# Attention and channel filter: sum and difference of x's two channel tiles, fp32 theta and phi in two column groups, theta's second high copy by DMA

**Profiler page.** How to read it: one execution, slowest core, us unless ns; L and a number is a source line. 1 busy time by engine, 2 the same in 40 slices (tenths; PEclk the granted TensorE clock), 3 DMA queues, 4 the chain that set the end, 5 groups by cost and what they waited for, 6 DMA issues and landing times.

```text
span 271.3 us, 4464 instructions
## 1 busy us (share of the span) xinstructions
PE 265.4 (98%) x1196; PEld 211.8 (78%) x1196; DVE 245.9 (91%) x456; ACT 243.2 (90%) x533; POOL 149.6 (55%) x79
## 2 busy tenths in 40 slices
PE   7999999999999999999999999999999999999994
PEld 3576778888888888888888888888887888888873
DVE  4998999999999999999999999999999999999953
ACT  4999999999999999998999999999999989998772
POOL 1585747574565747546673764667466475745100
PEclk9999999999999999999999999999999999999999
DMA  7978085582847657284673828467283855317044
GB/s 198 270 208 212 23 234 169 175 223 81 193 142 225 180 170 182 88 218 149 203 201 144 180 79 246 157 197 206 98 182 124 234 169 172 77 71 178 1 157 155
DMA packets 17380, 44.57 MB, mean 164 GB/s; under 512 B 2654, under 2 KB 3578, under 8 KB 16122
## 3 DMA queue, kind: packets, MB, share of 16 engines
q1 hardware_dynamic: 16682, 44.00, 56.4%
q10 hardware_dynamic: 688, 0.46, 0.5%
HBM read 17.45 MB, written 16.78 MB: 126 GB/s over the span
## 4 chain that ended last, share of the span: by engine, by line
PE 94%; DVE 2%; DMA 2%; ACT 0%; issue 0%; SPq 0%
PE psY L1009 10%; PE psY L988 8%; PE psY L990 7%; PE psY L989 7%; PE psV L1128 6%; PE psY L1112 6%; PE psY L1128 5%; PE psV L1112 5%; PE psV L988 3%; PE psV L990 3%; PE psV L989 3%; PE psX L1066 3%; PE psV L1096 3%; PE psV L1133 3%; PE psZ L1066 3%; PE psY L1118 3%
## 5 line engine op out<-in xcount | busy, mean ns | idle before, releaser
L457 POOL TENSOR_TENSOR prob_lo<-prob,prob_hi 128x1024 fp32r<-128x1024 f32 x30 | 72.1, 2404 | 59.7 <-ACT prob L537 32.5
L450 POOL TENSOR_TENSOR x_lo<-x_raw,x_hi 128x1024 fp32r<-128x1024 f32 x30 | 72.0, 2399 | 35.5 <-ACT x_hi L504 34.0
L504 ACT CAST x_hi<-x_raw 128x1024 fp32r<-128x1024 f32 x30 | 31.5, 1052 | 6.8 <-PE psY L1096 5.2
L526 ACT ACTIVATE psX<-psX,neg_max 128x256 f32<-128x256 f32 x60 | 26.7, 445 | 3.0 <-DVE neg_max L777 3.0
L526 ACT ACTIVATE psZ<-psZ,neg_max 128x256 f32<-128x256 f32 x60 | 27.4, 468 | 0.0
L709 DVE TENSOR_TENSOR thetaphi<-psY,thetaphi_rest 64x512 f32<-64x512 f32 x30 | 20.5, 682 | 3.8 <-ACT thetaphi_rest L508 3.1
L988 PE MATMUL psY<-x_hi,g_hi_w 128*128 128x512 f32 x56 | 22.2, 396 | 0.0
L990 PE MATMUL psY<-x_hi,g_lo_w 128*128 128x512 f32 x56 | 22.0, 393 | 0.0
L989 PE MATMUL psY<-x_lo,g_hi_w 128*128 128x512 f32 x56 | 22.0, 392 | 0.0
L715 DVE TENSOR_TENSOR theta_aug<-thetaphi,theta_aug 32x512 fp32r<-32x512 f32 x30 | 20.5, 683 | 0.9
L702 DVE TENSOR_REDUCE phi_pool<-thetaphi 32x128 f32<-32x512 f32 x30 | 20.2, 674 | 1.0
(11 more groups left out here) (189 smaller groups left out, 766.1 us busy)
## 6 DMA issues: line engine op xcount, KB each, us to landing
x_raw<-x SPq DMA_DIRECT2D x30, 512.0 KB, 5.1
out<-y SPq DMA_DIRECT2D x15, 1024.0 KB, 4.0
x_edge<-x_hi SPq DMA_DIRECT2D x64, 104.0 KB
x_edge<-x_lo SPq DMA_DIRECT2D x32, 104.0 KB
x_raw<-x SPq DMA_DIRECT2D x4, 256.0 KB, 4.5
out<-y SPq DMA_DIRECT2D x3, 256.0 KB, 2.1
band_rev<-ring SPq DMA_DIRECT2D x2, 128.0 KB, 6.9
out<-y ACTq DMA_DIRECT2D x1, 256.0 KB, 2.6
```

What stands on the lines that cost most here:

```text
L450: nc.gpsimd.tensor_tensor(x_lo[:, par, :, cols], x_raw[:, par, :, cols], x_hi[:, par, :, cols].bitcast(F32), ALU.subtract).then_inc(x_lo_r ...
L457: nc.gpsimd.tensor_tensor(prob_lo[:, h], prob[:, h], prob_hi[:, h].bitcast(F32), ALU.subtract).then_inc(prob_lo_ready, 1)
L504: nc.scalar.copy(x_hi[:, par, :, cols], x_raw[:, par, :, cols]).then_inc(x_hi_ready[h], 1)
L526: last = nc.scalar.activation(tiles[:, t, :], tiles[:, t, :], ACT.Exp, bias=neg_max[:, col:col + 1], accum_out=exp_sum[:, col:col + 1])
```

**Timings so far.**

| | before |
|---|---|
| time, median of 3 runs | 273.08 us (272.87 to 273.18) |
| span of the profiled execution | 271.3 us |
| TensorE (PE) busy | 265.4 us, 98% |
| VectorE (DVE) busy | 245.9 us, 91% |
| ScalarE (ACT) busy | 243.2 us, 90% |
| GpSimd (POOL) busy | 149.6 us, 55% |
| granted TensorE clock | 9 tenths or more in all 40 slices |
| HBM read and written | 17.45 and 16.78 MB |

**Task.**

```python
theta = einsum('bchw,kc->bkhw', x, theta_w)           # 32 channels, transposed to (n, k)
phi   = pool2(einsum('bchw,kc->bkhw', x, phi_w))      # 32 channels, 2x2 max pool, 256 positions
beta  = softmax(einsum('bnk,bkm->bnm', theta, phi))   # 1024 x 256
g     = pool2(einsum('bchw,kc->bkhw', x, g_w))        # 128 channels
o_in  = einsum('bcm,bnm->bcn', g, beta)
v     = gamma * einsum('bchw,kc->bkhw', o_in, o_w) + x
tpl   = circular 256 x 256 Toeplitz matrix of a symmetric 27-tap filter, zero in the middle
out   = v + einsum('fc,bchw->bfhw', tpl, v)
```

**Change tried.** The filter matrix is circular with symmetric taps, so its four 128 x 128 blocks are A, B, B, A. With s = x0 + x1 and d = x0 - x1 the filter becomes (A + B) s and (A - B) d, and the two output tiles are half the sum and half the difference of these. From the third image on:

- GpSimd writes `x_mix` (s and d); `x_hi` and `x_lo` are the split of it. The weights of theta, phi, g, the band and w2 get mixed counterparts.
- `filter_x` has three matmuls instead of four; the edge DMAs are gone.
- Theta and phi are fp32 matmuls of `x_mix`, with the first half of the positions on output partitions 0 to 63 and the second on 64 to 127 of one PSUM bank, in turn. They were fp32r with high and low weights side by side, followed by a copy (`take_thetaphi_rest`) and a sum (`sum_thetaphi`), which are gone.
- Theta's second high copy is an SBUF to SBUF DMA on the sync queue; it was two ScalarE copies. The two high copies of phi go from VectorE to ScalarE.
- VectorE writes `y` with a sum and a difference after ScalarE has halved the difference (`halve_difference`), and for the second half also the sum (`halve_sum`).

```diff
+            def mix_x(i, par, h):
+                cols = slice(h * HALF, (h + 1) * HALF)
+                pool.wait_ge(x_loaded[h][par], 16 * (i + par))
+                if not (is_number(i) and (i, par) == (1, 0)):
+                    pool.wait_ge(mixed_thetaphi_done, from_third(2, *preceding(i, par), 2))
+                    pool.wait_ge(x_lo_ready[h], from_second(1, *preceding(i, par), 1))
+                nc.gpsimd.tensor_tensor(x_mix[:, 0, cols], x_raw[:, par, 0, cols], x_raw[:, par, 1, cols], ALU.add)
+                nc.gpsimd.tensor_tensor(x_mix[:, 1, cols], x_raw[:, par, 0, cols], x_raw[:, par, 1, cols],
+                                        ALU.subtract).then_inc(x_mixed[h], 1)
...
+            def copy_theta(i, par):
+                sp.wait_ge(theta_hi_ready, upto(2, i, par, 2))
+                sp.dma_start(theta_aug[K:2 * K, par, :].bitcast(F32), theta_aug[0:K, par, :].bitcast(F32)).then_inc(theta_transferred, 16)
...
+            def mixed_theta_phi(i, par):
+                if is_number(i) and (i, par) == (1, 0):
+                    pe.wait_ge(proj_mix_ready, 1)
+                pe.wait_ge(o_in_lo_ready[1], upto(1, i, par, -1))
+                for t in range(CT):
+                    for h in range(2):
+                        pe.wait_ge(x_mixed[h], from_third(1, i, par, 1))
+                        last = nc.tensor.matmul(mixed_thetaphi(h), proj_mix[:, t, 0:2 * K], x_mix[:, t, h * HALF:(h + 1) * HALF],
+                                                start=t == 0, stop=t == CT - 1)
...
+                if is_mixed(i):
+                    last = three(out_bank(i, par, h, f), (band_mix_hi[:, f, :], band_mix_lo[:, f, :]), x_parts(par, f, h), True, False)
+                    last.then_inc(x_used[h], 1)
+                    return
```

The order of the work of one image on ScalarE:

```diff
-                gT_high(i, par)
-                probabilities_high(i, par, 0)
                 if has_next(i, par):
                     theta_high(ni, npar, 0)
+                    theta_high(ni, npar, 1)
+                probabilities_high(i, par, 0)
                 probabilities(i, par, 0)
                 if has_next(i, par):
-                    take_thetaphi_rest(ni, npar, 1)
+                    split_phi_high(ni, npar)
                 probabilities_high(i, par, 1)
...
-                for h in range(2):
-                    theta_copy(ni, npar, h)
                 if has_next_but_one(i, par):
                     x_high(i + 1, par, 0)
                 o_in_high(i, par, 0)
-                for h in range(2):
-                    exp_sums(ni, npar, h)
+                exp_sums(ni, npar, 0)
+                halve_difference(i, par, 0)
+                exp_sums(ni, npar, 1)
                 ln_sums(ni, npar)
                 if has_next_but_one(i, par):
                     x_high(i + 1, par, 1)
-                for f in (1, 0):
-                    out_of_psum(i, par, 1, f)
-                if has_next_but_one(i, par):
-                    take_thetaphi_rest(i + 1, par, 0)
+                halve_difference(i, par, 1)
+                halve_sum(i, par)
+                gT_high(ni, npar)
```

And on VectorE:

```diff
-                sum_thetaphi(ni, npar, 0)
+                gT_low(i, par)
                 pool_phi(ni, npar, 0)
-                gT_low(i, par)
+                pool_phi(ni, npar, 1)
...
                 theta_low(ni, npar, 0)
+                theta_low(ni, npar, 1)
+                split_phi(ni, npar)
                 pool_g(ni, npar, 0)
-                sum_thetaphi(ni, npar, 1)
-                pool_phi(ni, npar, 1)
-                split_phi(ni, npar)
-                theta_low(ni, npar, 1)
+                if is_mixed(i) and not (is_number(i) and (i, par) == (1, 0)):
+                    unmix_out(*preceding(i, par), 1)
                 pool_g(ni, npar, 1)
                 maxima(ni, npar, 0)
                 o_in_low(i, par, 0)
                 maxima(ni, npar, 1)
-                out_of_psum(i, par, 0, 1)
                 o_in_high(i, par, 1)
-                out_of_psum(i, par, 0, 0)
                 o_in_low(i, par, 1)
+                unmix_out(i, par, 0)
                 shifts(ni, npar)
```

More of the change, by code:

```diff
@@ L88, in attention_then_channel_filter @@
         idle_operand = sb("idle_operand", [P, HALF], F32R)
+        proj_half = sb("proj_half", [P, CT, 2 * K + CG])
+        proj_mix = sb("proj_mix", [P, CT, 2 * K + CG])
+        g_mix_hi = sb("g_mix_hi", [P, CT, CG], F32R)
+        g_mix_lo = sb("g_mix_lo", [P, CT, CG], F32R)
+        band_mix = sb("band_mix", [P, CT, P])
+        band_mix_hi = sb("band_mix_hi", [P, CT, P], F32R)
+        band_mix_lo = sb("band_mix_lo", [P, CT, P], F32R)
+        o_mix = sb("o_mix", [P, CT, P])
+        w2_mix_hi = sb("w2_mix_hi", [P, CT, P], F32R)
+        w2_mix_lo = sb("w2_mix_lo", [P, CT, P], F32R)
         x_raw = sb("x_raw", [P, 2, CT, HW])
+        x_mix = sb("x_mix", [P, CT, HW])
         x_hi = sb("x_hi", [P, 2, CT, HW], F32R)
@@ L156, in attention_then_channel_filter @@
         phi_ones_ready = sem("phi_ones_ready")
+        proj_half_ready = sem("proj_half_ready")
+        proj_mix_ready = sem("proj_mix_ready")
+        g_mix_hi_ready = sem("g_mix_hi_ready")
+        g_mix_ready = sem("g_mix_ready")
+        band_mix_ready = sem("band_mix_ready")
+        band_mix_hi_ready = sem("band_mix_hi_ready")
+        band_mix_split = sem("band_mix_split")
+        o_mix_ready = sem("o_mix_ready")
+        w2_mix_done = sem("w2_mix_done")
+        w2_mix_hi_ready = sem("w2_mix_hi_ready")
+        w2_mix_split = sem("w2_mix_split")
         x0_loaded = [[sem("x0_loaded00"), sem("x0_loaded01")], [sem("x0_loaded10"), sem("x0_loaded11")]]
@@ L230, in from_second, with from_third, is_mixed @@
             return upto(per_image, i, par, within) - per_image
+        def from_third(per_image, i, par, within):
+            return upto(per_image, i, par, within) - 2 * per_image
+        def is_mixed(i):
+            return not (is_number(i) and i == 0)
         def following(i, par):
@@ L241, in over_images @@
             image(0, 1)
-            with engine.Fori(1, PAIRS - 1) as i:
+            image(1, 0)
+            image(1, 1)
+            with engine.Fori(2, PAIRS - 1) as i:
                 image(i, 0)
@@ L358, in store @@
             def store(i, par):
-                for h in range(2):
-                    for f in range(CT):
-                        sp.wait_ge(out_evacuated[h][f], upto(1, i, par, 1))
+                if is_mixed(i):
+                    sp.wait_ge(y_unmixed, from_third(2, i, par, 2))
+                else:
+                    for h in range(2):
+                        for f in range(CT):
+                            sp.wait_ge(out_evacuated[h][f], upto(1, i, par, 1))
                 sp.dma_start(out_v[2 * i + par], y[:, par]).then_inc(y_stored[par], 16)
+            def copy_theta(i, par):
+                sp.wait_ge(theta_hi_ready, upto(2, i, par, 2))
+                sp.dma_start(theta_aug[K:2 * K, par, :].bitcast(F32), theta_aug[0:K, par, :].bitcast(F32)).then_inc(theta_transferred, 16)
             def image(i, par):
@@ new lines, in o_mixes @@
+            def o_mixes():
+                pool.wait_ge(o_loaded, 16)
+                for f, op in enumerate((ALU.add, ALU.subtract)):
+                    last = nc.gpsimd.tensor_tensor(o_mix[:, f, :], o_sb[:, 0, :], o_sb[:, 1, :], op)
+                last.then_inc(o_mix_ready, 1)
+            def mix_x(i, par, h):
[7 more added lines that the diff above has]
+                                        ALU.subtract).then_inc(x_mixed[h], 1)
@@ L473, in _ @@
             prob_low(0, 0, 0)
+            mix_x(1, 0, 0)
             prob_low(0, 0, 1)
+            mix_x(1, 0, 1)
             x_low(1, 0, 0)
+            o_mixes()
+            band_mixes()
             x_low(1, 0, 1)
@@ L480, in image @@
                     return
+                if has_next_but_one(i, par) and not is_second(i, par):
+                    mix_x(i + 1, par, 0)
                 if has_next(i, par):
-                    for h in range(2):
-                        pool.wait_ge(theta_lo_ready, upto(2, *following(i, par), h + 1))
-                        prob_low(i, par, h)
+                    prob_low(i, par, 0)
+                    if is_second(i, par):
+                        mix_x(i + 1, par, 0)
+                    prob_low(i, par, 1)
                 if has_next_but_one(i, par):
+                    mix_x(i + 1, par, 1)
                     for h in range(2):
@@ L510, in theta_high @@
             def theta_high(i, par, h):
-                act.wait_ge(thetaphi_summed, from_second(2, i, par, h + 1))
-                nc.scalar.copy(theta_aug[0:K, par, h * HALF:(h + 1) * HALF], thetaphi[0:K, h, :]).then_inc(theta_hi_ready, 1)
+                if is_mixed(i):
+                    act.wait_ge(mixed_thetaphi_done, from_third(2, i, par, h + 1))
+                    theta = mixed_thetaphi(h)[0:K, :]
+                else:
+                    act.wait_ge(thetaphi_summed, from_second(2, i, par, h + 1))
```

(90 more changed lines are left out.)

132 lines of the change are left out of this document (93 added, 39 removed).

**Estimate beforehand.** TensorE, busy 98% of the span, was taken as the bound. 14 x 0.93 = 13.0 us saved, less 2.8 us for the maxima-to-shift-row chain and about 1 us for start and end, gave 273.1 - 9.2 = 263.9, say 264 us; range 258.5 to 272.

**Outcome.** The kernel now needs 23.0% more time.

| | before | changed kernel |
|---|---|---|
| time, median | 273.05 us (4 runs) | 336.1 us (4 runs, 334.66 to 336.88) |
| ratio, 95% interval | | 1.2302, 1.227 to 1.2334 |
| span of the profiled execution | 271.3 us | 334.9 us |

What follows compares the result with a forecast made beforehand.

Steps and rivals of the forecast that it cites:

- engine times added one by one: Per mixed image, each engine's operations were summed separately: VectorE net about 0.9 us less, ScalarE about 1 us less, GpSimd 14.4 us.
- 0.6 to 0.7 us each: VectorE, per mixed image: price of each operation lost (two sums, two phi copies, two output copies) and of four unmixing operations gained.
- 14.4 us of a 15.1 us period, tight, but their inputs come early enough: GpSimd, per image: four half-size operations, about 4.8 us, on top of four of 2.4 us, would still fit the period.
- VectorE's net gain of 0.9 us an image: VectorE, per mixed image: six operations dropped against four unmixing operations added, net about 0.9 us less work.
- ScalarE's estimate: ScalarE, per mixed image: it was to lose about 1 us of work.
- The start, put at 1 us with the end: Start and end of the kernel: extra weights at the start and two-step unmixing at the end add about 1 us.
- The saving on TensorE, 0.93 us a period: TensorE, filter of each mixed image: four edge matmuls of 0.23 us removed, 13.0 us saved over 14 images.
- the chain of maxima and shift rows: Maxima through exponentials to shift rows: a 0.59 us copy between exponential groups, mostly offset, costs 0.2 us per image.
- The fp32 column groups, my strongest way to the slower side: TensorE, theta and phi: without overlap, 26 us added against 13 saved, about 287 us; slower overall was given 0.18.

**Why the prediction was wrong.**

I had forecast 264 us, with a range of 258.5 to 272; the kernel took 336.1 us.

**The main cause.** In the changed kernel, VectorE's operations with two inputs in SBUF meet GpSimd operations and stand until these end. The sum and difference of the second half took 1874 ns instead of 0.68 us (26 times), and phi's low part 2052 ns instead of 415 ns (15 times). Both lie on the path by which TensorE gets its PSUM banks back. With the same work and order on GpSimd, but one SBUF input for each of these operations (sum and difference left out, max pools in their place), the kernel took 277.56 us. So 58.5 of the 63 us were this contention, the waits and the lower clock that followed from it included. The Trainium skill, in "SBUF — State Buffer", section "Who interferes with whom", says that a VectorE instruction with two SBUF inputs contends with a GpSimd instruction that reads SBUF, and that the later of the two stands until the other has finished. The traces agree: phi's low part began at 163.06 inside a GpSimd operation and ended 0.27 us behind its end. With one input from PSUM, in the kernel that took 277.56 us, it took 0.41 us although the same GpSimd operation (prob_lo) was running.

**The step that failed: engine times added one by one.** I priced the new VectorE operations at "0.6 to 0.7 us each" and GpSimd at "14.4 us of a 15.1 us period, tight, but their inputs come early enough". The durations are right for an engine alone (0.68 us a piece, x_mix 1.30 us). They do not hold for the two engines together. The cost of a VectorE operation that meets a GpSimd operation stood at nothing in the sum, and it was 1.2 us for each of the 26 and 1.6 us for each of the 15. GpSimd's work fitted as a question of capacity (about 14.5 us in a period of 15.57 us without contention), but that left hardly any time in which VectorE could read two SBUF operands. GpSimd's busy time was 149.6 us before and 235.4 us after.

**The sign that was in the diff and in the profile.** The change dropped a wait of GpSimd for `theta_lo_ready` ahead of prob_lo. The waits of the kernel before:

```profile
POOL prob_lo L457 <- DVE theta_aug L715: 27.2, 15, 2.4
```

It spent 27.2 us in this wait, on an engine off the critical path, and no data passed between the two operations. The prediction did not mention it. Taken out of the kernel before, with nothing else, it cost 23.8 us (296.79 us). In the changed kernel theta's low part reads PSUM and needed no guard (1.40 us for two, beside x_mix); phi's low part and the new sum and difference did.

**VectorE's net gain of 0.9 us an image** became a loss: 245.9 us busy before, 292.3 us after. The count of its work was right: with contention removed in the mixed images it was busy 238.5 us, and 233.7 us with it gone in the second image as well, 12.2 us less than before or 0.9 us for each of 14 images. ScalarE's estimate held, 243.2 to 228.2 us, about 1 us an image.

**The lower clock, not foreseen.** TensorE now waits for g_pool 1.6 and 2.1 us in an image. In 7 of 13 periods the granted clock then fell, to 0.50 for 3.3 us in one of them. Neighbouring periods with and without it lasted 21.0 and 19.8 us, so my estimate is 7 x 1.2, or about 8 us in all.

**The start, put at 1 us with the end.** The third image's transposed scores began 9.15 us later (58.52 against 49.37). In the second image four VectorE operations stood behind GpSimd's, three behind x_mix and one, phi's low part, behind prob_lo. With one wait that moved x_mix and that prob_lo behind them, in the kernel that took 277.56 us, the scores of the second image came 4.0 us earlier and the time was 274.1 us. The start still was later than before: the transposed scores of the first three images began at 19.16, 37.98 and 55.86 us, against 17.42, 33.17 and 49.37. So the start was still 6.5 us late, and this took all that the periods saved there: 13 x 0.48, about 6.3 us. In the first image, 1.7 us late, there is contention again, which no run removed. In the kernel that took 274.1 us GpSimd mixes the weights there, phi's low part at 10.31 us took 1.29 us beside GpSimd's x_lo instead of 0.28, two x_lo of VectorE took 0.97 and 1.09 instead of 0.69, and TensorE waited 1.41 us for phi. In the second image 1.76 us was TensorE waiting for prob_lo; in the third TensorE was busy 17.2 us between the second's transposed scores and its own, against 16.2 before. The rest was not taken apart.

**The saving on TensorE, 0.93 us a period.** Without contention the period was 15.57 us, 0.48 us under the 16.05 of before. So the saving was there, but 0.48 us where I had 0.93 less 0.2 us for the chain of maxima and shift rows. In that kernel TensorE waits for the shift rows only once, in the last image, 0.97 us. From the fp32 matmuls' start to the transposes 1.87 us pass (166.62 to 168.49), as counted; 0.23 us in front of the filter's second tile and some starts of 0.3 us make up part of the rest.

**The fp32 column groups, my strongest way to the slower side, did not cost anything.** Four fp32 matmuls in two column groups took 1.94 us, and two in sequence had taken 1.88 us. The Trainium skill, in "TensorE: Matmul & The Clock Gate", Part 3 on packing small matmuls, says that matmuls in different row or column tiles of the array run concurrently; this trace agrees for fp32 with 64 columns each. I had the slower side right as a possibility but for a cause that was not there.

**Could the change pay after all?** Not by a guard like this one: the changed kernel, complete, with GpSimd's first prob_lo held back until VectorE's two-input operations are done, took 322.63 us, with TensorE waiting 28.0 us in 13 images for prob_lo. Even the kernel with contention removed in the mixed images and in the second, which leaves real work out, took 274.1 us; the contention left in its first image is worth 1.7 us at most, by my estimate, so such a kernel would come out within 1 us of 273. So no version tried here beats 273 us. One that does all of its work and reads one operand of each of these operations from PSUM was not tried.

**What to carry to other kernels.**

Before moving work to an idle GpSimd, list VectorE's operations with two SBUF inputs and ask for each what GpSimd runs at that moment. Its busy share does not tell whether they meet: with GpSimd 55% busy and the guard in place all 15 of phi's low parts took 0.41 to 0.42 us, with GpSimd 70% busy and no guard all 15 took 1.45 us or more. Each meeting costs up to a whole GpSimd operation (2.4 us here). A wait between two engines that pass no data is a guard until shown otherwise: look for what would run beside what without it. Where a VectorE operation must run beside GpSimd, let one of its two operands come from PSUM.

**What the runs showed of the hardware.**

- A VectorE tensor_tensor of 128x512 with both inputs in SBUF took 0.64 us a piece with GpSimd idle (1.28 us for two) and up to 2.29 us in a GpSimd operation; with one input in PSUM it did not lengthen (0.67 us at 171.39 us, inside an x_lo of 2.37 us; a 32x256 one took 0.41 us inside a prob_lo of 2.39 us), nor did a max pool with one SBUF input (0.68 us).
- The waiting goes both ways: GpSimd's x_mix took 1.71 us beside VectorE's sum and difference, against 1.30 us elsewhere. Two VectorE operations in a row can meet two GpSimd operations: 3.96 and 4.10 us for a pair.
- A VectorE cast from SBUF to SBUF, with one input, waited as well: 1.25 us (at 26.14 us, beside x_mix, in the kernel that took 277.56 us) against 0.28 us when x_mix was held back until it was done.
- After waits of about 2 us TensorE's clock fell to 0.50 in some periods and stayed up in others: in the changed kernel a matmul that had waited 2.10 us at 150.73 was followed at steps of 0.23 us, one that had waited 2.12 us at 170.39 at steps of 0.42 us.
